# Two-block attention kernel on one core: q and k split by marks, front copies on ScalarE, attended products over rows set side by side

## The diff under test

1. **q and k.** A row of ones is added to `xn` (through `one_cen`, a bias of `center_copy`, and `one_floor`, a lower bound in the step that makes `xn`), so that the products of 49 rows add the biases, and `bqk` goes. The high and low parts are told apart by columns of one value for each partition: `q_mark`, `k_mark` and `k_sign`, made once in `setup_marks`. ACT writes q in one pass and k in two halves of 512 pixels; DVE adds the low parts in one pass for q and one for each half of k. `q_high_again` and `k_low_copy` go. The first `score_rows` of image 0 waits for the first half of k alone.
2. **Front copies.** `gram_copy`, `copy_wma` and `copy_wmc` are in ACT's list instead of DVE's.
3. **attended.** A tile `E` holds, for each pixel half, the last 64 channels of X on one half of the partitions and rows of `pr4` beside them. POOL copies the channels (`rows_beside`), ACT the rows (`copy_pr`), and one product of 96 or of 128 rows per half takes the place of the products with `wcom` and `wmtB`. `copy_wmt` writes `wE` instead of `wmtB`.
4. **Order.** The lists of all engines are written in another order; 17 `keep_warm` instead of 19 and 6 `keep_hot` instead of 9 are left.

```diff
+        E_ROWS = (slice(0, 96), slice(0, P))
+        PR_ROWS = (slice(CB, CB + C6), slice(0, C6))
...
-                    pe.wait_ge(*qk_s(b, 4))
-                    pe.wait_ge(*ql_s(b, 2))
+                    pe.wait_ge(*ql_s(b, 3 if b else 2))
+                elif t == 1 and b == 0:
+                    pe.wait_ge(*ql_s(b, 3))
...
+                pe.wait_ge(*pe_s(c, 4))
                 for n in range(2):
                     mm(t.R[TAIL[n]], pair[c % 2].wmt[:, 0:P], pair[c % 2].X[:, n, :], start=True, stop=False, skip_group_check=True)
-                for odd in range(2):
-                    for n in range(2):
-                        mm(t.R[TAIL[n]][:, odd * QB:(odd + 1) * QB], wcom[rows(n), odd, 0:P], t.pr4[rows(n), :],
-                           start=False, stop=False, skip_group_check=True)
-                for n in range(2):
-                    last = mm(t.R[TAIL[n]], pair[c % 2].wmtB[rows(n), 0:P], pair[c % 2].X[rows(n), 2, :], start=False, stop=True,
+                for n in range(2):
+                    r = E_ROWS[n]
+                    last = mm(t.R[TAIL[n]], pair[c % 2].wE[r, n, 0:P], pair[c % 2].E[r, n, :], start=False, stop=True,
                               skip_group_check=True)
                 last.then_inc(ap_s.of(c), 1)
...
-                for odd in range(2):
-                    for n in range(2):
-                        mm(ps[rows(n), odd * QB:(odd + 1) * QB], wcom[rows(n), odd, P:C], t.pr4[rows(n), :],
-                           start=False, stop=False, skip_group_check=True)
-                mm(ps, pair[c % 2].wmtB[:, P:2 * P], pair[c % 2].X[:, 2, :], start=False, stop=True,
-                   skip_group_check=True).then_inc(ap_s.of(c), 1)
+                for n in range(2):
+                    r = E_ROWS[n]
+                    last = mm(ps[rows(n), :], pair[c % 2].wE[r, n, P:C], pair[c % 2].E[r, n, :], start=False, stop=True,
+                              skip_group_check=True)
...
+            t_product(3)
+            keep_warm()
+            sp_out_a(2)
+            keep_warm()
+            sp_out_b(2)
+            ci1_product(3)
             map_mean(2)
-            t_product(3)
+            ci2a(3)
             attended_a(2)
-            ci1_product(3)
-            ci2a(3)
-            sp_out_b(2)
-            keep_warm()
...
+            def setup_marks():
+                dve.wait_ge(s_w1, 16)
+                by16 = ident.rearrange("p (n c) -> p n c", n=2)
+                v.tensor_reduce(mk16[:], by16[:, :, QK:2 * QK], AX_X, ALU.add)
+                v.tensor_reduce(mk48[:], by16[:, :, 3 * QK:4 * QK], AX_X, ALU.add).then_inc(s_mk, 1)
+                dve.wait_ge(s_mk, 1)
+                v.scalar_tensor_tensor(q_mark[:], mk16[:, 0:1], -1.0, mk16[:, 1:2], ALU.mult, ALU.subtract)
+                v.tensor_tensor(k_mark[:], mk48[:, 0:1], mk48[:, 1:2], ALU.add).then_inc(s_mk, 1)
+                dve.wait_ge(s_mk, 2)
+                v.tensor_scalar(one_floor[:], k_mark[:], 1024.0, None, ALU.mult)
+                v.tensor_scalar(one_cen[:], k_mark[:], 1.0 / 1024.0, None, ALU.mult).then_inc(s_mk, 1)
+                v.tensor_tensor(k_sign[:], q_mark[:], k_mark[:], ALU.subtract).then_inc(s_mk, 1)
+                dve.wait_ge(s_mk, 4)
+                v.tensor_scalar(k_sign[:], k_sign[:], 2.0, 1.0, ALU.mult, ALU.add).then_inc(s_mk, 1)
...
-                v.tensor_tensor(s.xn[0:SPN, :], s.row_ps[0:SPN, :], s.cen[:], ALU.mult).then_inc(xn_s.of(b), 1)
+                v.scalar_tensor_tensor(s.xn[0:SPN, :], s.row_ps[0:SPN, :], one_floor[0:SPN, 0:1], s.cen[:],
+                                       ALU.max, ALU.mult).then_inc(xn_s.of(b), 1)
...
-                for n in range(2):
-                    p = slice(n * SP2, n * SP2 + 32)
-                    last = v.scalar_tensor_tensor(s.qs[p, :], q_ps[b][p, :], bqk[p, 0:1], s.qs[p, :].bitcast(F32),
-                                                  ALU.add, ALU.subtract)
-                last.then_inc(ql_s.of(b), 1)
-            def k_low(b):
-                s = one[SLOT1[b]]
-                dve.wait_ge(*qk_s(b, 2))
-                v.scalar_tensor_tensor(s.ks[32:64, :], k_ps[32:64, :], bqk[32:64, 2:3], s.ks[32:64, :].bitcast(F32),
-                                       ALU.add, ALU.subtract).then_inc(ql_s.of(b), 1)
+                v.scalar_tensor_tensor(s.qs[:], q_ps[b], q_mark[:, 0:1], s.qs[:].bitcast(F32),
+                                       ALU.mult, ALU.add).then_inc(ql_s.of(b), 1)
+            def k_low(b, n):
+                s = one[SLOT1[b]]
+                px = slice(n * HB, (n + 1) * HB)
+                dve.wait_ge(*qk_s(b, n + 2))
+                v.scalar_tensor_tensor(s.ks[:, px], k_ps[:, px], k_mark[:, 0:1], s.ks[:, px].bitcast(F32),
+                                       ALU.mult, ALU.add).then_inc(ql_s.of(b), 1)
...
-            def gram_copy(c, k):
-                dve.wait_ge(*gp_s(c, k + 1))
-                w = (C, CB)[k]
-                v.tensor_copy(front.gram[:, k * C:k * C + w], front.F[k][:, 0:w]).then_inc(ge_s.of(c), 1)
...
-            def copy_wma(c):
-                dve.wait_ge(*mp_s(c, 1))
-                v.tensor_copy(front.wma[:], front.F[0][0:CH, 0:2 * C].rearrange("p (h c) -> p h c", h=2)).then_inc(mae_s.of(c), 1)
-            def copy_wmc(c):
-                dve.wait_ge(*mp_s(c, 3))
-                v.tensor_copy(pair[c % 2].wmc[:, 0, :], front.F[0][:, 0:C6]).then_inc(mce_s.of(c), 1)
-                for n in range(2):
-                    v.tensor_copy(pair[c % 2].wmc[rows(n), 1 + n, :], front.F[0][rows(n), C6:2 * C6]).then_inc(mce_s.of(c), 1)
...
-                for k in range(2):
-                    last = a(wcom[:, k, :], par("wcoT"), ACT.Copy, scale=parity[:, k:k + 1])
+                for n in range(2):
+                    for i in range(2):
+                        last = a(pair[i].wE[PR_ROWS[n], n, :], par("wcoT")[PR_ROWS[n], :], ACT.Copy)
...
-                a(s.cen[:], s.cen_ps[0:SPN, :], ACT.Copy).then_inc(rb_s.of(b), 1)
+                if b == 0:
+                    act.wait_ge(s_mk, 3)
+                a(s.cen[:], s.cen_ps[0:SPN, :], ID, bias=one_cen[0:SPN, 0:1]).then_inc(rb_s.of(b), 1)
...
+                act.wait_ge(*qkp_s(b, 1))
+                a(s.qs[:], q_ps[b], ACT.Copy).then_inc(qk_s.of(b), 1)
+            def k_high(b, n):
+                s = one[SLOT1[b]]
+                px = slice(n * HB, (n + 1) * HB)
                 if b == 0:
-                    act.wait_ge(s_ln, 6)
-                act.wait_ge(*qkp_s(b, 1))
-                a(s.qs[:], q_ps[b], ID, bias=bqk[:, 0:1]).then_inc(qk_s.of(b), 1)
-            def k_high(b):
-                s = one[SLOT1[b]]
+                    act.wait_ge(s_mk, 5)
                 act.wait_ge(*qkp_s(b, 2))
-                a(s.ks[:], k_ps[:], ID, bias=bqk[:, 1:2]).then_inc(qk_s.of(b), 1)
-            def q_high_again(b):
-                s = one[SLOT1[b]]
-                act.wait_ge(*ql_s(b, 1))
-                for n in range(2):
-                    p = slice(n * SP2, n * SP2 + QK)
-                    last = a(s.qs[p, :], q_ps[b][p, :], ID, bias=bqk[p, 0:1])
-                last.then_inc(qk_s.of(b), 1)
-            def k_low_copy(b):
-                s = one[SLOT1[b]]
-                act.wait_ge(*ql_s(b, 2))
-                a(s.ks[96:128, :], s.ks[32:64, :].bitcast(F32), ACT.Copy).then_inc(qk_s.of(b), 1)
+                a(s.ks[:, px], k_ps[:, px], ACT.Copy, scale=k_sign[:, 0:1]).then_inc(qk_s.of(b), 1)
...
-                a(pair[c % 2].wmtB[:, 0:P], front.F[1][:, C:C + P], ACT.Copy).then_inc(mte_s.of(c), 1)
-                for n in range(2):
-                    a(pair[c % 2].wmtB[rows(n), P + n * CB:P + (n + 1) * CB], front.F[1][rows(n), C + P:2 * C],
-                      ACT.Copy).then_inc(mte_s.of(c), 1)
+                for n in range(2):
+                    a(pair[c % 2].wE[rows(n), n, :], front.F[1][rows(n), C:2 * C], ACT.Copy).then_inc(mte_s.of(c), 1)
...
+            def copy_pr(c):
+                t = back[SLOT2[c]]
+                act.wait_ge(*es_s(c, 1))
+                act.wait_ge(*pr_s(c, 1))
+                for q in range(4):
+                    n, h = divmod(q, 2)
+                    a(pair[c % 2].E[PR_ROWS[n], n, h * QB:(h + 1) * QB], t.pr4[q * C6:(q + 1) * C6, :],
+                      ACT.Copy).then_inc(pe_s.of(c), 1)
...
+            def rows_beside(c):
+                pool.wait_ge(*X_s(c, 2))
+                g.tensor_copy(pair[c % 2].E[:], pair[c % 2].X[:, 2:3, :].broadcast_to([P, 2, HB])).then_inc(es_s.of(c), 1)
...
             exps(2, 5)
-            exps(2, 6)
-            copy_k_norms(1)
-            relu_normed(2, 1)
-            exps(2, 7)
             gelu(0, 0)
             gelu(0, 1)
+            exps(2, 6)
+            exps(2, 7)
+            spatial_tanh(0, 0)
+            spatial_tanh(0, 1)
...
+            copy_attT(3)
             pad_sp(3, 0)
             pad_sp(3, 1)
-            copy_attT(3)
+            copy_wma(3)
+            copy_wmt(3)
```

(29 more changed lines are left out.)

572 lines of the change are left out of this document (280 added, 292 removed).

## The computation

```python
xn = (x_attn - u) / jnp.sqrt(s + EPS)          # 48 channels, normed over channels at each pixel
qkv = _bn(jnp.einsum('oc,bchw->bohw', w_qkv, xn * ln_w + ln_b), ...)
attn = jax.nn.softmax(jnp.einsum('bcn,bcm->bnm', q, k) * scale, axis=-1)   # 16 channels, 1024 x 1024 pixels
out = jnp.einsum('bcn,bmn->bcm', v, attn)
y = _bn(jnp.einsum('oc,bchw->bohw', w_proj, relu(concat([out, x_skip]))), ...)
```

```python
conv_x = conv2d(conv2d(v_, dw1_w, dw1_b), dw2_w, dw2_b, padding=1, groups=C)
t = conv2d(ar, cp_in_w, cp_in_b)                              # 32 channels
ci1 = conv2d(t.mean((2, 3), keepdims=True), ci1_w, ci1_b)
ci2 = conv2d(conv2d(conv2d(t, ci2a_w, ..), ci2b_w, ..), ci2c_w, ..)   # 3x3, then 7x7 dilated by 3
channel_map = conv2d(t * ci1 * ci2, cp_out_w, cp_out_b)
attened = (attened + channel_map) * sigmoid(sp_out(gelu(x1) * x2))
out = (attened + conv_x * sigmoid(channel_map.mean())) @ proj_w.T + proj_b
```

## Baseline

| | |
|---|---|
| time, median of 2 runs (lowest to highest) | 360.13 us (359.5 to 360.75) |
| the profiled execution | 361.83 us |
| its span, first to last instruction | 359.8 us |
| mean granted clock of TensorE | 0.970 of 2.4 GHz |

### One profiled run, no edit

The page is one execution under the profiler, slowest core; times in us unless marked ns, Lnnn a source line. Parts: engine busy times, 40 slices in busy tenths (PEclk is TensorE's granted clock), DMA queues, the critical chain, the costliest instruction groups (busy, mean ns, idle before and its releaser), DMA issues.

```text
span 359.8 us, 5354 instructions
## 1 busy us (share of the span) xinstructions
PE 331.9 (92%) x2138; PEld 167.1 (46%) x2138; DVE 258.2 (72%) x471; ACT 185.3 (52%) x324; POOL 24.2 (7%) x35
## 2 busy tenths in 40 slices
PE   7888999999999999999999999999998888897995
PEld 5655633433476545535435564442444543543431
DVE  5678478432889668997884887879659998277463
ACT  3366276646433695566526884375237844426220
POOL 3221000000022100200000100001000001000000
PEclk9997699999999999999999999999999999689999
DMA  8920000000000013000002130000021030013005
GB/s 224 298 68 4 0 2 1 0 2 0 0 3 0 2 31 70 0 2 1 2 29 59 33 70 0 2 0 2 0 87 33 1 71 0 2 31 70 0 2 175
DMA packets 6070, 12.38 MB, mean 34 GB/s; under 512 B 2078, under 2 KB 2718, under 8 KB 5918
## 3 DMA queue, kind: packets, MB, share of 16 engines
q1 hardware_dynamic: 5790, 11.79, 12.5%
q10 hardware_dynamic: 256, 0.26, 0.3%
HBM read 5.32 MB, written 3.15 MB: 24 GB/s over the span
## 4 chain that ended last, share of the span: by engine, by line
PE 71%; ACT 14%; DVE 6%; DMA 4%; issue 2%; SPq 1%; POOL 1%; ACTq 0%; DVEq 0%
ACT pT L2078 5%; PE psR L831 4%; PE psA L646 3%; DMA up<-up 3%; PE psO L656 3%; DVE nmp L1440 2%; PE psB L699 2%; ACT up L2178 2%; PE psO L580 2%; PE psA L831 2%; PE psA L627 2%; DMA x<-x_dram 1%; PE psA L679 1%; PE psB L714 1%; PE psR L927 1%
## 5 line engine op out<-in xcount | busy, mean ns | idle before, releaser
L1594 DVE SCALAR_TENSOR_TENSOR dd<-spp,wt,dd 112x1024 f32<-112x1024 f32 x32 | 41.0, 1282 | 0.9 <-ACT dd L2199 0.2
L1583 DVE SCALAR_TENSOR_TENSOR cx<-cpA,dw2w,cx 128x1024 f32<-128x1024 f32 x32 | 40.8, 1276 | 0.0
L2078 ACT ACTIVATE pT<-psA 128x1024 f32<-128x1024 f32 x24 | 24.5, 1023 | 15.9 <-PE psA L646 15.8
L1440 DVE TENSOR_REDUCE nmp<-psA 128x2 f32<-128x1024 f32 x20 | 24.5, 1223 | 7.3 <-PE psA L627 7.1
L656 PE MATMUL psO<-pT,vt 128*64 128x512 f32 x96 | 25.7, 616 | 0.2
L1583 DVE SCALAR_TENSOR_TENSOR cx<-cpB,dw2w,cx 128x512 f32<-128x512 f32 x32 | 23.8, 744 | 1.4 <-ACT cx L2118 1.4
L831 PE MATMUL psR<-up,wb 128*32 128x256 f32 (+1 forms) x336 | 20.5, 382 | 0.5 <-DMA up<-up 0.4
L2460 POOL TENSOR_TENSOR gr<-gvar,mhalf 128x2 f32<-128x2 f32 x8 | 6.5, 818 | 134.3 <-DVE gvar L1382 134.3
L2091 ACT ACTIVATE xm<-x 128x1024 f32<-128x1024 f32 (+1 forms) x8 | 6.7, 835 | 16.1 <-PE psO L686 11.8
L831 PEld LDWEIGHTS psR<-up,wb 128*32 128x32 f32 (+1 forms) x336 | 9.7, 109 | 9.2 <-issue 2.7
L646 PE MATMUL psA<-qs,ks 64*128 64x512 f32 x48 | 12.2, 498 | 1.6
(11 more groups left out here) (446 smaller groups left out, 729.4 us busy)
## 6 DMA issues: line engine op xcount, KB each, us to landing
up<-up SPq DMA_DIRECT2D x12, 200.0 KB, 3.1
x<-x_dram SPq DMA_DIRECT2D x4, 512.0 KB, 7.8
out_dram<-x SPq DMA_DIRECT2D x8, 256.0 KB, 2.0
wt<-params_dram SPq DMA_DIRECT2D x1, 1151.5 KB, 7.3
tp<-tp SPq DMA_DIRECT2D x8, 136.0 KB, 2.4
x<-x_dram SPq DMA_DIRECT2D x8, 128.0 KB, 7.1
out_dram<-x SPq DMA_DIRECT2D x8, 128.0 KB, 2.3
wt<-params_dram ACTq DMA_DIRECT2D x1, 213.5 KB, 5.5
```

The lines of the kernel that those rows point to most:

```text
L1440: v.tensor_reduce(s.nmp[:, n, i:NKT:4], score_ps[b][t % 2][:].rearrange("p (r k) -> p r k", r=2), AX_X, ALU.max, negate=True).then_inc(nm_ ...
L1583: v.scalar_tensor_tensor(acc, img, dw2w[:, blk, tap:tap + 1], acc, ALU.mult, ALU.add).then_inc(cv_s.of(c), 1)
L1594: v.scalar_tensor_tensor(acc, t.spp[:, dy:dy + HH, dx:dx + WW], par("w_spdw")[:, tap:tap + 1], acc, ALU.mult, ALU.add).then_inc(dv_s.of(c), 1)
L2078: a(s.pT[t % 2][:], s.scoreT_ps[:], ACT.Exp, scale=QK ** -0.5).then_inc(ex_s.of(b), 1)
```

## Timing with the edit

The kernel now needs 2.1% less time.

The changed kernel takes 353.0 us (median of 11 executions, 348.06 to 360.8), the kernel before 359.7 us (10 executions, 357.15 to 365.52): 6.7 us less. The ratio is 0.979, 95% interval 0.9736 to 0.9845; it leaves out executions more than 1.5% above the fastest of their kernel, and so keeps 6 of the 12 of the changed kernel, the profiled one counted. The profiled execution took 353.39 us, 8.4 less than that of before (361.83). So the change is faster and inside the forecast range, though not surely by 2%; between the profiled executions it gave two thirds of the 12.2 us that the sum gave.

What follows compares the result with a forecast made beforehand. The prediction took PE as the bound, with DVE bounding 270.8 to 303.3 us. Its terms, -1.6 - 1.5 - 1.5 - 2.6 - 0.9 - 4.1 = -12.2 us, took 361.83 to 349.6, times 0.995 gave 348 us; range 340 to 357.

Steps and rivals of the forecast that it cites:

- The clock: Half-clock stretches at the head and from 312 to 318 us: half of each fall saved, -1.5 us each.
- Split of k: Image 0's head: from k's product to the score products, 1.6 us gained by the second row, 2.4 by the first.
- Image 1's split: Less ACT work on image 1's q and k while PE waits for ACT: -1.5 us, between 0 and -2.3.
- attended: Products with E replace those with wcom and wmtB: attended_a -0.3, attended_b -1.0, together -1.3 us an image.
- The middle: 62 to 270 us, bound by PE: attended -2.6, fewer fillers -1, new waits +1; -2.6 us in all.
- The +1 for new waits: In the middle, front copies in ACT's queue and gelu(0) between two steps of exps(2) cost 1 us.
- The third rival: Image 0's front: with three keep_hot fewer, PE's clock falls to 1.2 GHz; 20 us lost, 368 us; chance 0.07.
- The first rival: ACT's queue: seven more copies an image delay PE, 1.8 us an image, 7 in all; 355 us; chance 0.25.
- DVE's stretch: 270.8 to 303.3 us, bound by DVE: five small copies leave it, -0.9 us, between 0.4 and 1.8.
- POOL waits, DVE does not: POOL's 128x1024 copy for image 3 in the stretch DVE bounds costs DVE nothing: 0 us.
- The tail: From t_weights(3) on: ci2a(3) earlier -2.3, attended(3) -1.3, copy_pr(3) +1.0, clock -1.5; together -4.1 us.
- the number +1.0: At the end, copy_pr(3)'s four passes ahead of channel_gate(3) in ACT's queue cost 1.0 us, between 0 and 1.9.

Runs made afterwards that it cites:

- e7: e4 with gram_copy, copy_wma and copy_wmc moved back from ACT's list to DVE's; median 352.9 us, 348.0 at full clock.
- e12: e4's order with attended as in the kernel before (wcom and wmtB, no E, no copy_pr), run for a profile; 354.97 us at clock 0.979.
- e4: Changed kernel with fillers in image 0's front and at the head, and rstd_rows(3) put back; median 348.8 us, 346.4 at full clock.
- e1: Changed kernel with four more fillers in the front of image 0 (ten keep_hot instead of six); median 354.1 us, ratio to before 0.9825.
- e10: e9 with POOL's copy for image 3 later and four fillers more; median 350.0 us, 346.6 at full clock.
- e9: e4 with channel_gate ahead of copy_pr on ACT and PE's wait for copy_pr behind attended_a's X products; median 352.9 us, 347.3 at full clock.
- e8: e4 with POOL's 128x1024 copy for image 3 made four times; median 351.7 us, 349.0 at full clock.
- e5: Kernel before with ten fillers more, at the head and ahead of sp_in(3); median 355.3 us, ratio to before 0.989.

## Review

### Why the prediction was right, and where it was wrong

**Time and sign** held: 353 us lies between 340 and 357. The 348 us were too low, and the step that failed is the clock.

**The clock, -1.5 at the head and -1.5 at the end.** I took half of each fall as saved, and of the 10.1 us given away I had read 6.2. The falls of a kernel are not fixed to its waits as I had read them from one profile: those at the end were saved in full in this execution, the one at the head not at all, and three new ones came up. That the clock falls where it did not before was one of my own signs of being wrong, and it came. Over all executions the mean clock went from 0.974 to 0.966, which at 2.5 to 2.9 us for 0.01 costs 2 us where 3 were to be gained. With those 5 us set aside, the sum gave 12.2 - 3.0 = 9.2 us, and the runs at equal clock show 7.3 to 8.3.

**Split of k:** 2.2 us for 1.6 at the first score row, which follows the first half of k, the cheaper end of my bounds. At the second and the fourth it is 1.7, the forecast's number, but not by its path: DVE has the second half ready at 23.22 us, and PE is in three `keep_warm` until the second row starts at 24.54. Image 1's split, -1.5, measured -1.1 to -1.5.

**attended:** -1.2 us for -1.3 an image, of the mechanism that the earlier trace rows showed: pairs that ran together are replaced by products that cannot. The undoing is worth 2.4 us for 2.9 and not 7. The rule of the Trainium skill, "TensorE: Matmul & The Clock Gate", section "Why this matters for your kernels", that products with few rows on distinct row groups run concurrently, has the trace of before on its side: 10 ns between the pair. The products with E share rows, and follow each other by 0.86 us.

**The middle:** -2.6 forecast, +2.5 in the profile, -0.7 at full clock with up to 1.7 of fillers in it. What failed is, again, that its clock was taken as given. The +1 for new waits had the wrong sign as far as the front copies go: on ACT they gained some 0.8 us (e7). With attended's 2.1 (e12) that is 2.9, of which e4's fillers may take 1.7 back; the rest, some 0.5, is open. The third rival had part of the mechanism, since the fall at `sp_in(0)` goes with the fillers and the one at `gram_w(0)` does not (e1), and missed the size: a fall of 4 us here or there, not 20. The first rival's seven copies for an image are ten by the code (gram two, `wma` one, `wmc` three, `pr4` four), and still cost nothing there.

**DVE's stretch:** -1.2 for -0.9, but from parts that I had priced wrongly. The copies that left were worth 1.1 us here (e7), since the queue waits for the gram; and POOL's copy, which I took at 0, cost DVE 0.66 and the stretch 0.3 (e10). Some 0.4 of the -1.2 stays open. "POOL waits, DVE does not" was wrong. The Trainium skill, "SBUF — State Buffer", section "SBUF: two separate sides", has the one that starts second blocked, whichever it is. The trace agrees: in the earlier trace rows DVE was first, at 272.12 us POOL; in e9, where POOL's copy began inside a step of DVE, the copy took 1.69 us and DVE lost nothing. It was no cost for each copy, as e8 shows.

**The tail:** `ci2a(3)` starts 6.03 us behind `t_weights(3)` instead of 8.29, 2.3 less, the number forecast, and that is luck. Most of the stretch before was at half clock; in e5 it is 7.83, of which its fall gave away 1.6, so at full clock some 0.2 is left, by estimate. Its rows were no limit, as it starts without a wait. What I overlooked is `copy_attT(3)`, which the change puts ahead of `pad_sp(3)` in ACT's queue: PE's wait for it fell from 1.26 to 0.42 us. Before:

```profile
309.53 0.90 PE L768 MATMUL psB<-wt,attT 96*96 96x192 f32 x4 [1.26 <-ACT attT L2147]
```

And now:

```profile
303.94 0.89 PE L772 MATMUL psB<-wt,attT 96*96 96x192 f32 x4 [0.42 <-ACT attT L2118]
```

Against that stands 0.5 us more between `ci2a(3)` and `ci2b(3)`. `copy_pr(2)` is now ahead of the copy of `ci2a(3)`'s product in ACT's queue, which starts 0.65 us behind the product instead of 0.07; without `copy_pr`, in e12, it is 0.07 again, and 0.45 of the 0.5 is gone. So attended of image 2 was not free. For `copy_pr(3)` the number +1.0 came out (from the end of `ci2b(3)` to attended 2.93 us, before 1.94), but the copies are 0.4 of it (2.54 in e12); the other 0.6 comes with the order, in which `sp_out_b(3)` and a filler now stand behind `map_mean(3)` and PE waits 0.62 for DVE ahead of it. The last attended was right at -1.2. In all the tail gave 5.2 us, 2.9 to 4.5 of it the clock's.
